# A block of convolution, attention and experts: the centred tokens kept channels-first, the convolution's part added to the result later, and a new order of the last products

**Profile.** One profiled execution on the slowest core, in us unless ns is written; L12 is line 12 of the kernel. 1 busy time (PEld: TensorE's weight loads), 2 busy tenths in 40 slices (PEclk: granted clock), 3 DMA queues, 4 the chain that ended last, 5 costly groups with the idle time before them and its releaser, 6 DMA issues.

```text
span 86.1 us, 1669 instructions
## 1 busy us (share of the span) xinstructions
PE 76.1 (88%) x627; PEld 63.0 (73%) x627; DVE 57.0 (66%) x109; ACT 36.1 (42%) x91; POOL 52.0 (60%) x88
## 2 busy tenths in 40 slices
PE   1999999899999998997999999999894699989930
PEld 1889599789999967996999997669452398546400
DVE  1145400527995999999989967076327859999930
ACT  0442203796786349610000003559824611099800
POOL 5108999998896999999999750003304400147910
PEclk9999999999999999999999999999999555555555
DMA  0411441018900000000000000000000000000023
GB/s 0 125 37 27 109 65 14 9 30 258 252 12 0 4 8 0 0 4 0 0 0 11 0 0 0 0 8 0 0 0 0 0 8 0 0 0 0 0 52 70
DMA packets 5258, 2.37 MB, mean 28 GB/s; under 512 B 4433, under 2 KB 4786, under 8 KB 5250
## 3 DMA queue, kind: packets, MB, share of 16 engines
q1 hardware_dynamic: 4545, 2.00, 9.7%
q10 hardware_dynamic: 704, 0.26, 1.3%
HBM read 0.81 MB, written 0.26 MB: 12 GB/s over the span
## 4 chain that ended last, share of the span: by engine, by line
PE 35%; DVE 23%; issue 3%; ACT 2%; DVEq 0%
PE ps L645 10%; DVE prod L308 6%; DVE image_all L1084 6%; PE ps L632 4%; PE ps L732 3%; PE ps L802 3%; PE ps L789 3%; PE ps L751 2%; PE ps L832 1%; PE ps L767 1%; PE ps L714 1%; PE ps L674 1%; DVE tok_c L1251 1%; DVE prod L1247 1%; PE ps L698 1%
## 5 line engine op out<-in xcount | busy, mean ns | idle before, releaser
L544 PE MATMUL ps<-wide_ident 128*128 128x128 f32 x86 | 12.4, 299 | 1.8 <-POOL wide_ident L391 1.8
L1084 DVE TENSOR_TENSOR image_all<-ps,images 128x896 f32<-128x896 f32 (+4 forms) x8 | 13.2, 1689 | 0.4 <-PE ps L632 0.4
L544 PEld LDWEIGHTS ps<-wide_ident 128*128 128x128 f32 x86 | 11.2, 208 | 2.8 <-POOL wide_ident L391 1.8
L645 PE MATMUL ps<-wide_ident,image_all 128*128 128x128 f32 (+2 forms) x100 | 11.7, 274 | 0.9 <-DVE image_all L1084 0.9
L645 PEld LDWEIGHTS ps<-wide_ident,image_all 128*128 128x128 f32 (+2 forms) x100 | 10.9, 139 | 1.2 <-DVE image_all L1084 1.2
L632 PE MATMUL ps<-wide_ident,prod 128*128 128x128 f32 x81 | 9.9, 275 | 0.2
L632 PEld LDWEIGHTS ps<-wide_ident,prod 128*128 128x128 f32 x81 | 8.8, 141 | 0.8 <-DVE prod L308 0.7
L304 POOL TENSOR_TENSOR my<-prob,hat 128x384 f32<-128x384 f32 x8 | 7.9, 1008 | 0.7 <-DVE ps L304 0.7
L308 POOL TENSOR_TENSOR prod<-my,hat 128x1152 f32<-128x1152 f32 x3 | 8.0, 2650 | 0.2
L308 DVE TENSOR_TENSOR prod<-ps,hat 128x1152 f32<-128x1152 f32 x6 | 7.9, 1350 | 0.1
L929 ACT ACTIVATE sampT<-ps 128x128 f32<-128x128 f32 x2 | 0.8, 398 | 15.5 <-PE ps L698 15.5
(11 more groups left out here) (195 smaller groups left out, 147.7 us busy)
## 6 DMA issues: line engine op xcount, KB each, us to landing
images<-images SPq DMA_DIRECT2D x2, 300.0 KB, 4.1
images<-images SPq DMA_DIRECT2D x2, 280.0 KB, 3.6
x_tok<-in_x SPq DMA_DIRECT2D x4, 64.0 KB, 2.3
x_rows<-in_x SPq DMA_DIRECT2D x1, 128.0 KB, 3.1
x_rows<-in_x ACTq DMA_DIRECT2D x1, 128.0 KB, 3.4
expert<-in_expert_w SPq DMA_DIRECT2D x4, 32.0 KB
out_dram<-prod SPq DMA_DIRECT2D x2, 64.0 KB, 2.3
out_dram<-prod ACTq DMA_DIRECT2D x2, 64.0 KB, 2.5
```

The costliest lines, as they stand in the source:

```text
L544: pe.matmul(pbank(bank, P), ident, ident, start=True, stop=True)
L645: ins = pe.matmul(ps[0:last, SAMPLED, c * NJ:(c + 1) * NJ], taps[:, ty % SLOTS, tx, c, 0:last], ident, start=(ty == 0 and tx == 0 and c == 0),
L1084: v.tensor_tensor(taps[:, ty % SLOTS, t0:t1, :, y0 * NI:y1 * NI], bcast(coef_rows(ty, t0, t1).rearrange("p (t j) -> p t j", j=P)[:, :, y0 ...
```

**Old kernel.**

- median of 3 runs: 88.04 us (87.92 to 88.28)
- the profiled execution: 87.82 us
- its span: 86.1 us
- mean granted TensorE clock: 0.890
- busy: TensorE, VectorE, ScalarE, POOL: 76.1, 57.0, 36.1, 52.0 us
- instructions in the span: 1669

**Computes.**

```python
x = x + _L0_conv_ref(_gn(x), ...)          # out = (sampled * mask).sum(taps) @ w_out + b_out
t = _to_tokens(x)                          # 8 images of 256 tokens of 32 channels
t = t + _L1_attn_ref(_ln_t(t))             # softmax(x x^T) x, over the normalised tokens
t = t + _L1_ffn_ref(_ln_t(t), ...)         # router softmax, two best of 8 experts, gated sum
```

**Modification.** The centred tokens are no longer made a second time with tokens on partitions. VectorE copies each `TOK_T` bank to a new tile `tok_cT` (`keep_tokT`), TensorE transposes the four pieces into bank 3 (`TOK_TURNED`), and VectorE copies that bank to `tok_c` in one instruction of 128x512, between its two `normalise` steps. `tokens`, `centre` and `tokens_first` are gone, with them the waits for `tok_ready` in `scores`. The tile `tok` now holds `x_tok` - 1 alone, without the convolution's output, and POOL makes it without a wait; so `tok2` lacks that output too, and `add_conv` adds it in PSUM after `residual`, with the 8 products per half that `tokens_first` had. TensorE's order changes: `att_to_tokens(0)` goes ahead of `weighted(1)`, `att_to_tokens(1)` behind the first `channels_first`, the six experts are split by the residual and convolution of the first half, and both `chosen_bias` products precede the total of the first half. Three dummy products are added before the second router product. The attention of half 0 goes to bank 5 and not 0, and `att_to_tokens` waits for both halves' values.

```diff
 WARM = {"start": 5, "group sums": 5, "squares": 4, "normalised": 1, "hats": 22, "layer norm": 5,
-        "projection weights": 1}
+        "projection weights": 1,
+        "second token norm": 2}
...
+        tok_cT = late_part(8).rearrange("p (a t) -> p a t", a=GA)
...
-        CONV_OUT, PV = 2, 6
+        TOK_TURNED, PV = 3, 6
         SCORE = (4, 5, 6, 7, 0, 1, 2, 3)
-        ATT_OUT = (0, 1)
+        ATT_OUT = (5, 1)
...
             for ga in range(GA):
                 t = slice(ga * GT, (ga + 1) * GT)
-                g.wait_ge(tok_centred, ga + 1)
-                g.tensor_scalar(tok[:, t, :], tok[:, t, :], -1.0, None, ALU.add).then_inc(tok_less_ready, 1)
+                g.tensor_scalar(tok[:, t, :].rearrange("p (h n) c -> p n h c", h=HALVES), x_tok[:, ga, :, :, :], -1.0, None,
+                                ALU.add).then_inc(tok_less_ready, 1)
...
-
-            def tokens_first(ga):
+            for ga in range(GA):
+                pe.wait_ge(tokT_kept, ga + 1)
+                for h in range(HALVES):
+                    ins = pe.transpose(pbank(TOK_TURNED, P, (ga * HALVES + h) * P), tok_cT[:, ga, h * P:(h + 1) * P], ident)
+            ins.then_inc(tok_turned, 1)
+
+            def add_conv(ga):
 
                 for side in range(2):
-                    out_ps = ps[64 * side:64 * side + 64, CONV_OUT + ga, 0:GT * C].rearrange("p (h n c) -> p h n c", h=HALVES, n=GI)
+                    out_ps = ps[64 * side:64 * side + 64, PV + ga, 0:GT * C].rearrange("p (h n c) -> p h n c", h=HALVES, n=GI)
                     for n in range(GI):
-                        ins = pe.matmul(out_ps[:, :, n, :], sampT[:, ga * GI + n, :, :],
-                                        w_out_bd[:, 2 * side:2 * side + 2, :], start=True, stop=True)
-                ins.then_inc(conv_out, 1)
+                        pe.matmul(out_ps[:, :, n, :], sampT[:, ga * GI + n, :, :],
+                                  w_out_bd[:, 2 * side:2 * side + 2, :], start=False, stop=False, skip_group_check=True)
...
-                    if SCORE[ga * GI + q] >= CONV_OUT and ga == 1:
-                        pe.wait_ge(tok_ready, SCORE[ga * GI + q] - CONV_OUT + 1)
+                    if SCORE[ga * GI + q] == TOK_TURNED:
+                        pe.wait_ge(tok_centred, 1)
...
                 pe.wait_ge(first_attT_ready if ga == 0 else attT_ready, 1)
+                pe.wait_ge(values_ready, GA)
...
-            tokens_first(0)
             scores(0)
-            tokens_first(1)
             scores(1)
             values_back()
             weighted(0)
+            att_to_tokens(0)
             weighted(1)
-            att_to_tokens(0)
-            att_to_tokens(1)
             pe.wait_ge(tok2_centred, 1)
             channels_first(2, tok_c, 0).then_inc(ln2T_done, 1)
+            att_to_tokens(1)
             pe.wait_ge(late_ready, 5)
             router(0)
+            keep_warm(EXPERT[1], WARM["second token norm"])
             pe.wait_ge(tok2_centred, 2)
+            pe.wait_ge(ln2T_ready, 1)
             channels_first(2, tok_c, 1).then_inc(ln2T_done, 1)
+            keep_warm(EXPERT[1], 1)
             router(1)
-            for n in EXPERT_ORDER[:6]:
+            for n in EXPERT_ORDER[:3]:
                 experts(n)
             residual(0)
+            add_conv(0)
+            for n in EXPERT_ORDER[3:6]:
+                experts(n)
             residual(1)
+            add_conv(1)
             turn_gates()
             experts(5)
             experts(6)
             chosen_bias(0)
+            chosen_bias(1).then_inc(bias_done, 1)
             pe.wait_ge(pair_summed, 1)
             pe.wait_ge(vector_summed, 2)
             pe.matmul(total(0, 0, GI), ident, moe[:, 0].rearrange("p q h c -> p h q c"), start=False, stop=True,
                       skip_group_check=True).then_inc(residual_done, 1)
-            chosen_bias(1).then_inc(bias_done, 1)
...
-            def tokens(ga):
-
-                v.wait_ge(conv_out, ga + 1)
-                v.tensor_tensor(tok[:, group(ga), :].rearrange("p (h n) c -> p h n c", h=HALVES),
-                                     pbank(CONV_OUT + ga, GT * C).rearrange("p (h n c) -> p h n c", h=HALVES, n=GI),
-                                x_tok[:, ga, :, :, :].rearrange("p n h c -> p h n c"), ALU.add).then_inc(tok_ready, 1)
+            def keep_tokT(ga):
+
+                v.wait_ge(sqT_ready, ga + 1)
+                v.tensor_copy(tok_cT[:, ga, :], pbank(TOK_T[ga], HALVES * P)).then_inc(tokT_kept, 1)
...
-            v.wait_ge(x_tok_ready, 1)
+            keep_tokT(0)
+            keep_tokT(1)
             normalise(0)
-            tokens(0)
+            v.wait_ge(tok_turned, 1)
+            v.tensor_copy(tok_c[:, :, :].rearrange("p t c -> p (t c)"), pbank(TOK_TURNED)).then_inc(tok_centred, 1)
             normalise(1)
-            v.wait_ge(tok_ready, 1)
-            centre(0, tok, tok_centred)
-            tokens(1)
-            v.wait_ge(tok_ready, 2)
-            centre(1, tok, tok_centred)
```

More of the change, by code:

```diff
@@ L1197, in group @@
                 return slice(ga * GT, (ga + 1) * GT)
-            def centre(ga, src, centred):
-                g = group(ga)
-                then(v.tensor_reduce(tok_s[:, g], src[:, g, :], AX, ALU.add))
-                v.scalar_tensor_tensor(out=tok_c[:, g, :], in0=bcast(tok_s[:, g], 2, C), scalar=-1.0 / C,
-                                       in1=src[:, g, :], op0=ALU.mult, op1=ALU.add).then_inc(centred, 1)
             def sum_squares(ga, squared):
```

9 lines of the change are left out of this document (4 added, 5 removed).

**After the run.** The edit saved 3.1% of the run time.

| | before | changed |
|---|---|---|
| median of 4 runs each | 87.98 us (87.53 to 88.28) | 84.97 us (84.69 to 85.92) |
| profiled execution | 87.82 us, span 86.1 | 84.82 us, span 83.1 |
| mean granted clock | 0.890 | 0.962 |

The ratio is 0.9694 (95% interval 0.9637 to 0.9751): 3.0 us less, where 2.4 were forecast (85.6 us). Executions of one and the same kernel differ by where in it TensorE's clock rises and falls, so each experiment comes with its lowest and highest time, and the ratios leave out executions more than 1.5% above the fastest of their kernel. With more executions of the same kernel (experiment 5) the ratio was 0.9753 (0.9696 to 0.9809).

The account below looks back on a forecast made before the run. TensorE was taken to hold the end by half a microsecond, VectorE right behind, after a relay stage and a clock fall. 2.17 (logits) + 0.25 (end) = 2.42 off 87.82 gives 85.4, plus 0.22 for the median: 85.6 us, range 84.8 to 88.6.

Parts of the forecast that it names:

- Scores and exponentials: Attention's start: second half's scores start at 58.07, not 58.90; ScalarE's exponentials run without a gap, ending 62.20, not 62.62.
- The first half: First half's weighted sums and turn to tokens: turn possible at 61.88 against 63.67, 1.79 us earlier.
- The second half: Second half's turn back to tokens: `tok_c` ends at 65.88 and not 67.48, 1.60 us earlier.
- The logits: Second logits product (L1259): at 67.63, 2.17 us earlier, with the router at full clock and squares to deviation the later branch.
- TensorE up to the gates: TensorE's work between logits and gates: 5.7 us, to 73.1, ahead of 73.66, with half a microsecond to spare.
- POOL beside VectorE: POOL's earlier subtraction from the tokens, beside VectorE's scaling of the samples: taken at nothing, 0.3 as upper end.
- The end: Gates to last stores, both biases ahead of the total: between -0.53 (high clock) and +0.6 us (low); -0.25 taken.
- the clock falls by the logits: Rival: TensorE's clock falls by the logits all the same, so gates are turned late: 91 to 92 us; chance 15%.
- It falls between logits and gates: Rival: clock falls near 70.5, gates turn at +2.6, ScalarE loses about 1.7: 88.2 us, 87 to 89.5; chance 12%.

Follow-up runs that it names:

- experiment 5: The changed kernel again, with more executions, beside the kernel before: median 85.10 us (84.83 to 85.82), ratio 0.9753.
- experiment 8: The kernel before with nine dummy products in the gaps from the attention's turn to the second router product: 87.48 us, ratio 0.9998.
- experiment 7: The kernel before with the attention's new order, both biases ahead of the total and three dummies, without the token path: 87.58 us, ratio 1.001.
- experiment 9: The changed kernel with the attention's products in the old order and nine dummies in all to hold the clock: 85.72 us, ratio 0.9795.
- Experiment 10: The changed kernel with its six experts in one run ahead of both residual and convolution groups: 84.84 to 85.22 and 86.53 to 86.86 us.
- Experiment 11: The kernel before with the second bias ahead of the total, nothing else: 88.16 us, ratio 1.0042.
- Experiment 3: The changed kernel with the second bias behind the total again: 85.45 us, ratio 0.9718.
- Experiment 6: The kernel before with only the new token path and the split of the six experts: 91.80 us, ratio 1.0465.
- Experiment 4: The changed kernel with both products that turn the attention behind both weighted sums: two groups, 87.75 to 87.86 and 91.72 to 91.86 us.
- experiment 1: The changed kernel without its three dummy products: 84.81, 86.19, 89.53 and 90.73 us, median 87.86.

**Why the prediction was right, and where its sizes were off.**

The forecast, 85.6 us in 84.8 to 88.6 and faster at 76%, held. By its steps:

The profiled executions are 3.00 us apart, where the sum was 2.42: 0.19 less at the logits, 0.42 more at the end, and 0.29 in the start of the first `lnT`, of which 0.22 is luck of the two executions.

1. *Scores and exponentials.* Right. The copy of 128x512 took 0.68 (0.69 taken), the second `lnT` is ready 1.35 us behind the start of the first (1.60 forecast, since it overlaps the copy), and the exponentials run without a gap.
2. *The first half.* Right to 0.1 us: the attention's first turn 5.50 us behind the first `lnT`, 5.46 forecast.
3. *The second half.* Forecast: its `tok_c` ends 1.60 us earlier. Measured from `lnT`, 11.06 (67.48 - 56.42) became 9.60 (65.73 - 56.13): 1.46. The 0.14 arises mostly at the second weighted sums, which start 0.64 us behind the first turn (62.27 - 61.63) where 0.55 had been reckoned, and from there passes through ScalarE's copy, which ends at 63.80, to the turn at 63.85.
4. *The logits.* 2.17 forecast, 1.98 measured from `lnT`; 0.14 of the rest is that of step 3, 0.05 is ScalarE's branch (1.80 us from `tok_c` to the product, 1.75 reckoned). The late branch is ScalarE's deviation, as written.
5. *The share of the parts.* They do not add. To the logits the clock alone gives 0.51 (experiment 8), the token path 1.06 with the clock high at the router, so about 0.55 by itself, and the order 0.19 (0.70 of experiment 7 less 0.51): together 1.25. The whole gives 1.98. The order is worth 0.92 when the token path has brought the first weighted sums forward (experiment 9 against the changed kernel), and 0.19 when they come at their old time. The relay of this kernel has to be shortened at both hand-overs.
6. *TensorE up to the gates.* Forecast to end at 73.1 against gates at 73.66; it ended at 73.39 against 73.71. The work took 6.13 us, 5.7 reckoned, and the gates were turned 0.88 us behind the gate point and not 0.73. I had called this a cover with half a microsecond to spare. It had 0.3, and it is probably also what keeps the clock (experiments 8 and 10), which I had not seen.
7. *POOL beside VectorE.* Taken at nothing; nothing of it is seen: the four scalings of `samp` take 0.88 us together (0.89 before), and from them to `lnT` it is 4.73 us, 0.07 less than before. It was not tested alone.
8. *The end.* This is the term that was mis-sized: 0.25 taken between -0.6 and +0.53, 0.67 measured. I had put the likely fall of the clock into this stretch, and it fell only at 76.8, when the biases were about done (they end at 77.10). And both ends left out that experts 5 and 6 come sooner at a high clock: the gated product that waits for the first of them starts 3.39 us behind the gate point (76.22) and not 3.52 (78.62), so VectorE's last sum ends at +6.92 and not +7.06. Experiment 10, whose clock falls at 75.7, half a microsecond after they start, has the same 3.39 (77.20 - 73.81), and experiments 7, 8 and 11, whose clock is low ahead of these experts, have 3.51 and 3.52. Experiment 3 shows that the clock alone is enough where it holds to 79.6. Where it falls at 76.8, as in the profile of the change, the new order is part of the 0.67, by estimate with about 0.35. Experiment 11 shows that this order is a loss at the low clock, by +8.44 where +8.7 was written: its total ends at +7.19 and not at +7.50, since its two biases follow each other in 2.07 us and not in twice 1.22.

The rivals: *the clock falls by the logits* was put at 91 to 92 us. Experiment 6 comes close, at 91.8, with 11.00 us of work at 1.2 GHz where 11 were reckoned, though its fall is just behind the router and its attention in the old order. Experiment 4 has the fall ahead of the second router, at 66.2; where the clock came back at 73.0 the time was 87.8, which the rival had left out, and its other group is at 91.7 to 91.9. *It falls between logits and gates* was put at 88.2, within 87 to 89.5, with ScalarE losing 1.7 us; experiment 1 has it at 89.5, a microsecond of which is a late start, with a fall 12.2 us behind the first `lnT` where 14.1 were assumed (70.5 - 56.42), and ScalarE losing 3.3. Neither came to pass in the changed kernel, as far as the times of ten executions tell.

The granted clock stayed at 1.00 through 6.5 us of transposes alone, and in the changed kernel from 5.1 to 76.8 us, though it has four more transposes and 32 convolution records fewer ahead of the logits (the prediction wrote 16, which is one of the two groups). The Trainium skill ("TensorE: Matmul & The Clock Gate", "Part 4: PE-mode transpose") says that transposes do not count as busy in the way that other products do, which spoke for the first rival; these rows do not bear it out.

**What to carry to other kernels.**

When a change moves work on an engine with two clock levels, price the work at both, and look at the gaps it fills or opens: the new token path with the split experts costs 4 us in experiment 6 and is part of a gain of 3 in the whole change. Here dummies were needed only where the real work left a gap, and between logits and gates real work that was due anyway filled it. An ablation that changes the gaps measures the clock and not the part; hold the clock first (experiment 9), then compare, and count from a point behind the start, since a late start alone is worth a microsecond here. And run a kernel several times before trusting one time, where its level depends on an execution's luck (84.8 or 90.7 us in experiment 1).

**What was not expected of the hardware.**

The clock does come back in a running kernel: in experiment 4 it rose at 73.0 after 6.8 us at 0.50, in which TensorE was busy for 6.75, and in experiment 1 at 79.5 after 10.2 us, busy throughout. In the kernel before it did not, after 6.10 us busy of 6.10, nor in experiment 6 after 11.00 of 11.00. Busy time as the profile counts it does not tell these apart, and what decides is left open. Also new was that executions of one kernel lie so far apart, in two groups 4 us apart in experiment 4 and over 5.9 us in experiment 1, with the mean clock lower in the longer ones. Where the clock first rises late, its fall comes late too: in experiment 4, the kernel before and experiment 1 the traces have it rise at 4.8, 5.7 and 7.9 us and fall at 66.2, 67.1 and 69.3. Whether it is this that decides between the groups was not tested.
